# Delta-rule stage: hinted loops over whole heads, k·state and k-transpose in one product, deferred output product, decay operand on ScalarE

### Which function is being tuned?

```python
# H, DK, DV, M = 8, 64, 64, 8
def step(S, inp):
    q_t, k_t, v_t, b_g, b_beta = inp
    S = S * jnp.exp(b_g)[..., None, None]
    kv = jnp.einsum('mbhk,mbhkv->mbhv', k_t, S)
    dv = (v_t[None] - kv) * b_beta[..., None]
    S = S + k_t[..., :, None] * dv[..., None, :]
    o_t = jnp.einsum('mbhk,mbhkv->mbhv', q_t, S)
    return (S, o_t)
_, ys = jax.lax.scan(step, S0, (qt, kt, vt, gt, bt))
o = jnp.einsum('tmbhv,hm->bthv', ys, mode_w)     # modes mixed by softmax weights
o = o * gate                                     # gate = sigmoid(x @ Wg)
return o.reshape(B, T, H * DV) @ Wo
```

### What does the change do?

Five edits, all in the delta-rule stage:

- PE, DVE, ACT, POOL and SP loop over heads with a flag that hints the back edge. PE, DVE, ACT and POOL then have the 4 blocks of a head unrolled in the body (8 trips, 7 for SP as before).
- The state tiles hold an identity beside the state, so one product with 128 columns gives both k·state and k turned; in the first chunk of a block only k is turned. ACT copies k from there, for the present chunk, into one buffer instead of two. It waits for DVE's read of the same bank.
- The output product of an iteration moves behind s3.
- The product with Wo for a block and the addition into x move into the first chunk of the next block; a last one stands behind the loop.
- `masks` moves from POOL (one 128x256 operation) to ACT (four 128x64 operations), at the head of ACT's iteration.

```diff
...
-kt = [sb(f"kt{i}", [P, U, C]) for i in range(2)]
-st = [sb(f"state{i}", [P, U, DV]) for i in range(2)]
+kt = sb("kt", [P, U, C])
+st_eye = [sb(f"state{i}", [P, U, 2, DV]) for i in range(2)]
+st = [t[:, :, 0, :] for t in st_eye]
 sg = sb("sg", [P, U, DV])
 r, u, u2 = sb("r", [P, U, DV]), sb("u", [P, U, DV]), sb("u2", [P, U, DV])
-arg_p, gram_p, inv_p, kt_p, su_p, w_p, o_p, x_bank = s.bank
+arg_p, gram_p, inv_p, ks_bank, su_p, w_p, o_p, x_bank = s.bank
+ks_p = ks_bank[:, :].rearrange("p (u w c) -> p u w c", u=U, w=2)
 y_p = su_p
 x_p = x_bank[:, :].rearrange("p (m a t) -> p m a t", m=2, a=SB)
 kg_p = su_p[:, U * DV:2 * U * DV].rearrange("p (u w) -> p u w", u=U)
...
+def hinted(eng, end):
+    return nc.Fori(0, end, engines=[eng.engine], hint_back_edge=True)
 @block.sync
 def _(sp):
...
                 last = mm(out[rows, i * C:(i + 1) * C], lhsT[rows, i, :], rhs[rows, i, :], start=start, stop=stop)
         return last
-    def back_ks(g, c, slot):
-        stood(std, g * (CB - 1) + c)
-        quads(su_p, kq[:, slot, :, :], st[c % 2]).then_inc(ksp, 1)
+    def back_ks(n, g, c, slot):
+        pe.wait_ge(ktd, n)
+        if c > 0:
+            stood(std, g * (CB - 1) + c)
+        else:
+            stood(kgd, g * (CB - 1))
+        for i in range(U):
+            for rows in halves:
+                if c == 0:
+                    last = mm(ks_p[rows, i, 1, :], kq[rows, slot, i, :], s.c("eye2")[rows, :], start=True, stop=True)
+                else:
+                    last = mm(ks_p[rows, i, :, :].rearrange("p w c -> p (w c)"), kq[rows, slot, i, :],
+                              st_eye[c % 2][rows, i, :, :].rearrange("p w c -> p (w c)"), start=True, stop=True)
+        last.then_inc(ksp, 1)
     def turn_qt(h, group, slot):
         if slot % CB in (0, CB // 2):
...
         stood(wait, h + 1)
         quads(inv_p, qt, term).then_inc(done, 1)
-    def turn_k(h, slot):
-        stood(ktd, h)
-        for i in range(U):
-            for rows in halves:
-                last = mm(kt_p[rows, i * C:(i + 1) * C], kq[rows, slot, i, :], s.c("eye2")[rows, :], start=True, stop=True)
-        last.then_inc(ktp, 1)
     def back_q(n, c, slot):
         stood(qgd, n + 1)
         for i in range(U):
...
     def back_s(n, g, c):
         pe.wait_ge(ktd, n + 1)
         stood(u2d, g * (CB - 1) + c + 1)
-        quads(su_p, kt[c % 2], u2).then_inc(sup, 1)
+        quads(su_p, kt, u2).then_inc(sup, 1)
     def decays(e, group, c):
...
         last.then_inc(argd, 1)
     def back_y(g):
-        pe.wait_ge(ogd, g + 1)
-        pe.wait_ge(wo_in, g * 32 + 32)
-        pe.wait_ge(yd, g)
+        if not (isinstance(g, int) and g < 0):
+            pe.wait_ge(wo_in, g * 32 + 32)
+        pe.wait_ge(ogd, g + 2)
         for i in range(TB):
             last = mm(y_p[:, i * P:(i + 1) * P], og[:, i * P:(i + 1) * P], wo[:, :], start=True, stop=True)
         last.then_inc(yp, 1)
...
         slot = par * CB + c
         hslot, eslot = (slot + 1) % RING, (slot + LAG) % RING
         hgroup = g + (c + 1) // CB
-        if back and c > 0:
-            back_ks(g, c, slot)
+        if back:
+            back_ks(n, g, c, slot)
         if horners:
             turn_qt(h, hgroup, hslot)
...
         if back:
             back_w(n, g, c)
+        if back and c == 0:
+            back_y(g - 1)
         if horners:
             horner(qtd, h, dd[:, hslot % CB, :, 0, :], s1p)
-            turn_k(h, hslot)
         if back:
             if c > 0:
                 back_q(n, c, slot)
...
                 back_s(n, g, c)
         if horners:
             horner(s1d, h, s1, s2p)
-        if back:
-            back_o(n, c, slot)
         decays(e + 1, g + 2, c)
         if horners:
             horner(s2d, h, s2, s3p)
-        if back and c == CB - 1:
-            back_y(g)
+        if back:
+            back_o(n, c, slot)
     pe.wait_ge(ready0, 2)
     for n in range(FIRST, 0):
         iteration(n // CB, n // CB % 2, n % CB, False, n == -1, n > FIRST)
-    with pe.Fori(0, H * B // 2) as gg:
-        for par in range(2):
+    with hinted(pe, H) as head:
+        for i in range(B):
             for c in range(CB):
-                iteration(gg * 2 + par, par, c, True)
+                iteration(head * B + i, i % 2, c, True)
+    back_y(H * B - 1)
 @block.scalar
 def _(act):
     A = nc.scalar.activation
-    def k_turned(h, par):
-        act.wait_ge(ktp, h + 1)
-        A(kt[par][:, :, :], units(kt_p), ACT.Copy).then_inc(ktd, 1)
+    def k_turned(n, g, c):
+        act.wait_ge(ksp, n + 1)
+        if c > 0:
+            act.wait_ge(kgd, g * (CB - 1) + c)
+        A(kt[:, :, :], ks_p[:, :, 1, :], ACT.Copy).then_inc(ktd, 1)
     def back_u(n, head, g, c):
         act.wait_ge(wp, n + 1)
...
         last.then_inc(dkd, 1)
         A(dq[:, :, :].rearrange("p u c -> p (u c)"), arg_p[:, U * C:2 * U * C], ACT.Exp).then_inc(dqd, 1)
+    def masks(e):
+        if not (isinstance(e, int) and e <= 0):
+            stand(act, argd, e, act_stood)
+        for i in range(U):
+            last = A(gm[:, i, :], s.c("upto"), ACT.Copy, scale=s.logdec[:, bass.ds(e, 1), i:i + 1].rearrange("p o u -> p (o u)"))
+        last.then_inc(gmd, 1)
     def fresh_x(G):
         A(x_p, s.c("eye16").rearrange("p (a t) -> p a t", t=SB).unsqueeze(1).broadcast_to([P, 2, SB, SB]), ACT.Copy).then_inc(xid, 1)
...
     def iteration(g, head, par, c, back):
         n = g * CB + c
+        masks(n + LAG + 1)
         if (back or g == -1) and c == 6:
             fetch_d(g + 1, not back)
-        if back or c == CB - 1 and n == -1:
-            k_turned(n + 1, (c + 1) % 2)
         if back:
+            k_turned(n, g, c)
             back_u(n, head, g, c)
         if back or g == -1:
             if c == 1:
...
     act.wait_ge(ready0, 2)
     for n in range(FIRST, 0):
         iteration(n // CB, 0, n // CB % 2, n % CB, False)
-    with act.Fori(0, H) as head:
-        with act.Fori(0, B // 2) as pair:
-            for par in range(2):
-                for c in range(CB):
-                    iteration(head * B + pair * 2 + par, head, par, c, True)
+    with hinted(act, H) as head:
+        for i in range(B):
+            for c in range(CB):
+                iteration(head * B + i, head, i % 2, c, True)
 @block.gpsimd
 def _(pool):
...
         last.then_inc(rot2, 1)
         pool.wait_ge(rot2, e + 1)
         before(pool, gramd, e)
-        before(pool, ktp, e - RING + 1)
-        if c > 0:
-            before(pool, ksp, g * (CB - 1) + c)
+        before(pool, ksp, e - RING + 1)
         q = RING + slot % 2
         TTT(kq[:, slot:q + 1:q - slot, :, :], t1[:, :, :, :], t2[:, :, :, :], ALU.add).then_inc(rotd, 1)
-    def masks(e):
-        before(pool, argd, e)
-        TTT(gm[:, :, :], per_unit(s.c("upto")), scalars(s.logdec, e), ALU.mult).then_inc(gmd, 1)
     def decayed_q(e, slot, n):
...
         e = n + LAG
         if back and 0 < c < CB - 1:
             stand(pool, std, g * (CB - 1) + c, pool_stood)
-            TTT(sg[:, :, :], st[c % 2][:, :, :], scalars(s.gam, n), ALU.mult).then_inc(sgd, 1)
-        masks(e + 1)
+            TTT(sg[:, :, :], st[c % 2], scalars(s.gam, n), ALU.mult).then_inc(sgd, 1)
         if back or e >= 0:
             decayed_q(e, (par * CB + c + LAG) % RING, n)
...
     G.memset(dd[:, :, :, :, :].rearrange("p c u w t -> p (c u w t)"), 0.0).then_inc(zeroed, 1)
     G.memset(qlog[:, :, :, :].rearrange("p c u t -> p (c u t)"), 0.0).then_inc(zeroed, 1)
-    G.memset(sg[:, :, :], 0.0).then_inc(ready0, 1)
+    G.memset(og[:, :], 0.0).then_inc(ready0, 1)
     pool.wait_ge(ready0, 2)
     for n in range(FIRST, 0):
         iteration(n // CB, n // CB % 2, n % CB, False)
-    with pool.Fori(0, H * B // 2) as gg:
-        for par in range(2):
+    with hinted(pool, H) as head:
+        for i in range(B):
             for c in range(CB):
-                iteration(gg * 2 + par, par, c, True)
+                iteration(head * B + i, i % 2, c, True)
 @block.vector
 def _(v):
...
         return src[:, bass.ds(e, 1), :].rearrange("p o u -> p (o u)").unsqueeze(2).broadcast_to([P, U, DV])
     def back_r(n, g, c):
-        v.wait_ge(ksp, g * (CB - 1) + c)
-        TTT(kg_p, units(su_p), scalars(s.gcol, n), ALU.mult).then_inc(kgd, 1)
+        v.wait_ge(ksp, n + 1)
+        TTT(kg_p, ks_p[:, :, 0, :], scalars(s.gcol, n), ALU.mult).then_inc(kgd, 1)
         for part in range(2):
             if c == max(PART[part].start, 1):
                 v.wait_ge(v_in[part], g * V_IN + V_IN)
...
     LATE_SUB = {2: (1, 4), 3: (5, 8), 4: (9, 12)}
     V.tensor_copy(identb[:, :], s.c("eye2"))
+    for t in st_eye:
+        V.tensor_copy(t[:, :, 1, :], per_unit(s.c("eye2")))
+    v.sem_inc(ogd)
     V.tensor_copy(pick[:, :], s.c("pick"))
     V.tensor_scalar(hide[:, :, :], per_unit(s.c("upto")), 1.0, 30000.0, ALU.subtract, ALU.mult).then_inc(ready0, 1)
     v.wait_ge(ready0, 2)
+    def add_y(g, bi):
+        yv = y_p[:, :].rearrange("p (t d) -> p t d", d=D)
+        v.wait_ge(yp, g + 2)
```

(37 more changed lines are left out.)

### Where does the old version spend its time?

The page is one execution under the profiler, slowest core; times in us unless marked ns, Lnnn a source line. Parts: engine busy times, 40 slices in busy tenths (PEclk is TensorE's granted clock), DMA queues, the critical chain, the costliest instruction groups (busy, mean ns, idle before and its releaser), DMA issues. The chain is left out here.

```text
span 3406.8 us, 130602 instructions
## 1 busy us (share of the span) xinstructions
PE 2627.9 (77%) x50267; PEld 2244.5 (66%) x50267; DVE 1808.2 (53%) x4523; ACT 1098.5 (32%) x3772; POOL 1624.6 (48%) x1718
## 2 busy tenths in 40 slices
PE   4824888888888888888888888888822279879997
PEld 3303778877877777787787787788711158855554
DVE  5632556555555655565565565556566646633333
ACT  2732333333333332333333333333312136522221
POOL 0208666666666666666666666666600025500000
PEclk7967999999999999999999999999956589979999
DMA  1373332332232233233333323231200000000000
GB/s 46 148 206 78 52 72 49 55 80 49 55 75 55 49 66 65 50 68 64 57 61 65 59 50 75 53 54 31 39 7 0 0 14 0 0 20 19 18 18 12
DMA packets 565676, 173.55 MB, mean 51 GB/s; under 512 B 479392, under 2 KB 540480, under 8 KB 564544
## 3 DMA queue, kind: packets, MB, share of 16 engines
q1 hardware_dynamic: 495360, 160.76, 21.7%
q10 hardware_dynamic: 69696, 4.33, 1.4%
HBM read 107.83 MB, written 57.15 MB: 48 GB/s over the span
## 5 line engine op out<-in xcount | busy, mean ns | idle before, releaser
L1132 POOL TENSOR_TENSOR t<-qk,tab 128x512 f32<-128x512 f32 x544 | 680.2, 1272 | 8.5 <-DMA qk<-qk_d 8.5
L1068 ACT ACTIVATE dk<-bank,lnb 128x64 f32<-128x64 f32 x1088 | 253.3, 315 | 540.4 <-PE bank L992 526.2
L1050 ACT ACTIVATE kt<-bank 128x256 f32<-128x256 f32 x257 | 98.9, 385 | 953.3 <-PE bank L956 793.2
L1141 POOL TENSOR_TENSOR kq<-t 128x512 f32<-128x512 f32 x272 | 344.6, 1267 | 90.2 <-POOL t L1132 45.3
L911 PE MATMUL bank<-s,qt 64*64 64x64 f32 x8224 | 360.9, 222 | 14.7 <-DVE s L1213 11.8
L911 PEld LDWEIGHTS bank<-s,qt 64*64 64x64 f32 x8224 | 330.4, 139 | 36.7 <-issue 21.4
L932 PE MATMUL bank<-kq 64*64 64x128 f32 x4336 | 314.3, 283 | 33.6 <-POOL kq L1141 20.6
L1204 DVE TENSOR_TENSOR ma<-bank,dk 128x512 f32<-128x512 f32 x271 | 187.3, 691 | 203.2 <-PE bank L932 170.7
L1146 POOL TENSOR_TENSOR gm<-const,logdec 128x256 f32<-128x256 f32 x272 | 167.0, 614 | 264.0 <-PE bank L992 261.8
L1153 POOL TENSOR_TENSOR qg<-kq,dq 128x256 f32<-128x256 f32 x271 | 197.5, 729 | 190.3 <-issue 189.6
L932 PEld LDWEIGHTS bank<-kq 64*64 64x64 f32 x4336 | 259.9, 142 | 41.0 <-issue 41.0
(11 more groups left out here) (348 smaller groups left out, 5804.7 us busy)
## 6 DMA issues: line engine op xcount, KB each, us to landing
d_img<-xblk SPq DMA_DIRECT2D x33, 512.0 KB, 2.6
tab<-tab_d SPq DMA_DIRECT2D x128, 128.0 KB, 3.1
qk<-qk_d SPq DMA_DIRECT2D x128, 128.0 KB, 2.8
qk<-qk_d SPq DMA_DIRECT2D x256, 64.0 KB, 2.4
dd<-d_img SPq DMA_DIRECT2D x396, 32.0 KB, 2.7
tab_d<-proj_tab SPq DMA_DIRECT2D x32, 384.0 KB, 6.4
m_img<-ma SPq DMA_DIRECT2D x264, 32.0 KB, 2.4
mblk<-m_img SPq DMA_DIRECT2D x33, 256.0 KB, 3.1
```

Source lines behind the costliest of these rows:

```text
L1068: last = A(dk[:, i, :], arg_p[:, i * C:(i + 1) * C], ACT.Exp, bias=s.lnb[:, bass.ds(e, 1), i:i + 1].rearrange("p o u -> p (o u)"))
L1132: last = TTT(dst[:, :, :, :], qk[:, :, part, t].unsqueeze(2).broadcast_to([P, 2, U, C]), tab[:, part, :, t].unsqueeze(1).broadcast_to([P, ...
L1141: TTT(kq[:, slot:q + 1:q - slot, :, :], t1[:, :, :, :], t2[:, :, :, :], ALU.add).then_inc(rotd, 1)
```

### What were the times without the change?

| What | Value |
|---|---|
| Median of 3 runs | 3386.48 us (3373.28 to 3389.03) |
| Profiled execution, its own time | 3408.66 us |
| Its span in the trace | 3406.8 us |
| Mean granted PE clock, whole span | 0.915 |
| Delta-rule stage: first to last product on the state | 357.1 to 2468.4 us |
| Stretch 1000 to 2400 us (21 blocks): PE busy, granted clock | 1181.96 us, 0.96 |
| Same stretch: DVE, ACT, POOL busy | 794.81, 441.56, 929.10 us |

### Did it help?

The edit saved 0.58% of the run time.

The changed kernel takes 3363.67 us (median of 20 runs, 3354.45 to 3380.62), the kernel before 3385.76 us in the same rounds: a ratio of 0.9942, 95% interval 0.9928 to 0.9957. That is 20 to 22 us faster, where 133 us were forecast, and outside the stated range. The profiled execution took 3368.95 us, 5 us above its median; that of the kernel before took 3408.66 us, 23 us above. So the two traces differ by some 18 us more than the times do, and no row tells where these lie.

A forecast was written before the change was run, and what follows sets the result against it. The prediction took PE to bound the delta-rule stage, with its idle time to be won: 65 + 100 - 32, about 133 us off 3386, gives 3253 us, range 3185 to 3335.

The forecast's parts named there:

- product order: Delta-rule chunks: the deferred output product fills PE's waits, about 150 us, a third comes back, 100 us remain.
- PE's idle time is what can be won, and the merged product hardly shortens its work: Delta-rule stage: PE busy 1181.96 of 1400 us; idle time between products can be won, the merged k product hardly helps.
- Edges, 65 us: PE's loop edges cost about 5 us plus 1; 15 become 7, hint hides part: 50 to 85 us saved, 65 taken.
- About 150 us, 0.6 us in each chunk, for the inverse and for ACT's u: In each of 256 chunks PE's waits for the inverse and ACT's u get filled, some 0.6 us, about 150 us.
- A third of the 150 us comes back, 50 us: s3 following s2 closely waits for DVE, and the DRAM round trip in sixth and seventh chunks: a third returns, 100 us remain.
- the way to slower: ACT's masks and k copy delay state update 0.5 us a chunk, block ends 2.5 us: about 3430 us; slower 0.08.
- The block's end, 1 us each, 32 us: At block ends gating (0.69 us) delays the inverse and DVE's x steps precede u2: 1 us a block, 32 us lost.

### Why was the prediction wrong?

**The main cause.** The change won what its waits promised and lost it on new ones: PE stood 168 us less ahead of the output product and of turn_qt (the first product of the inverse), and 165 us more ahead of the state update and of s3 (the last one). Some 18 of the 168 us are loop edges. The largest single loss, 70 us ahead of the state update, is the copy of k on ACT. In the kernel before it was made for the next chunk, a chunk ahead of its use; now it is made for the present chunk and stands, once a block, behind ACT's fetch of the inverse blocks. With the copy and u put ahead of the fetch, and nothing else altered, the changed kernel fell from 0.9942 to 0.9804 of the time before, about 47 us; that wait was gone, though 54 us more of waiting for the blocks themselves (60.3 against 6.3 us) came in its place, and the stops at the loop edges and inside products shrank too. With the product with Wo in another bank and DVE's two steps for x moved behind the step that the state update needs, it fell to 0.9877, and with the output product back between s2 and the decays to 0.9854. Looping over heads alone, with none of the other parts, gave 0.9906: the measured gain is about that of the loops, and no gain of the other parts together is seen.

**Step by step.** The forecast was a sum, 65 us from loop edges, 100 us from product order, less 32 us at the blocks' ends, from 3386 to 3253 us.

- *PE's idle time is what can be won, and the merged product hardly shortens its work.* Right. Back-to-back work fell by 50 us of 1564, and that includes less time at the lower clock.
- *Edges, 65 us.* Twice too high in the time: with the loops alone altered the kernel took 3352.78 us, 30 to 32 us less. An edge cost 5.9 us, as read, and 8 of them went, but the 7 that remain still cost 5.1 us each; the hint, which was to hide part of them, hid nothing that shows (the stops at the 7 edges are 24.4 us with it and 26.2 us without).
- *About 150 us, 0.6 us in each chunk, for the inverse and for ACT's u.* The sum was right, 45 + 105 = 150 us, by luck in part: the wait for u was read as one of every chunk, but 57 of its 105 us were in one chunk of eight, where u stood behind ACT's fetch. Moving the output product does not shorten that fetch.
- *A third of the 150 us comes back, 50 us.* This is the step that failed. 133 us came back: 63 us more ahead of s3, a wait that was named, and 70 us in the seventh chunk, where the state update now waits for the copy of k behind the same fetch. The copy of k was named only in the way to slower, at 0.5 us in every chunk; it came as up to 3.4 us once a block, since I did not follow ACT's order through the fetch in the seventh chunk, where the kernel before already shows ACT idle for 4.73 us ahead of its copy of k.
- *The block's end, 1 us each, 32 us.* Right in kind and too small in the waits: both causes named are there. PE waits 32 us more ahead of the state update in the first chunk, where DVE's two steps for x stand ahead of u2, which the state update reads (with them moved the kernel gained 22 us), and 24 us ahead of turn_qt, where the gating stands ahead of the inverse. Counted by periods the net loss is 0.5 us: in blocks without an edge the last one fell from 7.6 to 6.8 us and the first rose from 7.4 to 8.7 us.

**Was the deferral of the output product needed?** No. With it undone the changed kernel took 3336.71 us, a ratio of 0.9854, 0.9% less. The k product with 128 columns takes 0.88 us from start to start where k·state took 0.47, and so covers most of DVE's addition for the inverse by itself; the deferral then uncovers the addition for s2: PE stood 78 us ahead of s3 with it and 35 without.

**What stays open.** Three waits taken away one by one (the copy of k, the steps for x, the deferral) gave 1.4, 0.65 and 0.9%, but together, with the output product kept late in a block's first chunk, 1.9% (0.9751; 0.9716 to 0.9786) and not 2.9%. Part of the gap can be the base: the changed kernel ran on other chips than these, and without the hint it gave 0.9899, against which the three gains would be 1.0, 0.2 and 0.5%. The traces speak for a real gap all the same: the stage got 57, 29 and 28 us shorter one by one and 66 us with all three. The trace with all three shows DVE's wait for the blocks from DRAM at 65.6 us (45.3 in the kernel before, 21.9 in the changed kernel, 40.1 with the output product early alone) and PE's for the inverse blocks at 34.8 us (6.3 in the changed kernel). That a fixed round trip, which faster chunks run into, explains the missing part is not shown. Even this kernel is short of the forecast, a ratio of 0.961. What the move of the decay operand to ACT and the merged k product cost or give by themselves was not run.

### What carries over to other kernels?

An engine that works in order and also issues transfers holds up everything behind its wait for them, as ACT did here, idle for 6.88 us at one fetch. Before an operation is moved to it, or made just in time where it was made early, follow that engine's order through the rarest stage of the loop, not through the usual one. And when a wait is filled by moving work, look at what that work covered in its old place: here the same 0.47 us of products covered DVE's addition for s2. Ask too in which chunks a wait lies before it is spread over all of them: here more than half of the wait for u was in one chunk of eight, behind a fetch that the change left in place. Price the loop's edge from the trace, and take a reordering on trust only when each wait it opens has been priced in the same way.

### What did the runs show of the hardware that was not expected?

**Stalls inside a product.** PE stands still 203 us in the stage between instructions of one and the same product, which no semaphore separates. In the kernel after, 146 such gaps of over 0.3 us (median 1.0, longest 2.3 us) lie in the stage, and 113 of the 145 distances between them are within 2 of a multiple of 256 PE instructions; in the kernel before it is 126 of 177. Queue q8 for instructions brings 5.96 MB in 364 packets, 16 KB each. This is one, a product cut in two:

```profile
1338.75 0.41 PE L916 MATMUL bank<-r,inv 64*64 64x64 f32 x7
1339.95 0.50 PE L916 MATMUL bank<-r,inv 64*64 64x64 f32 x9 [0.79 <-issue]
```

The Trainium skill, page "Runtime: NRT & Kernel Launch", section "Instruction fetch mechanics", says that instructions come in blocks of 256 and that crossing a block's end is mostly hidden. The distances agree with the first. On the second, the stage holds some 84,500 matmuls and weight loads, about 330 times 256, so with 146 gaps more than half of the crossings show none; but those that show cost up to 2.3 us, and idle time inside products sums to 203 us, a tenth of the stage.

**A loop's edge, and what follows.** At an edge of the kernel after PE stops for 3.65 us and the next products are slow:

```profile
1380.40 0.66 PE L978 MATMUL bank<-ma,u 64*64 64x64 f32 x16
1384.72 1.12 PE L929 MATMUL bank<-const,kq 64*64 64x64 f32 x16 [3.65 <-issue]
...
1386.45 1.95 PE L949 MATMUL bank<-kq 64*64 64x128 f32 x16
```

The view by stretches (us of the stretch, busy time of PE, PEld, DVE, ACT, POOL, then the granted clock) has:

```profile
1376.00:1381.00 5.00, 4.76 (x118) 4.08 (x114) 2.30 (x5) 2.15 (x10) 3.53 (x3) 1.00 0.49 47
1381.00:1385.00 4.00, 0.34 (x9) 0.31 (x8) 1.02 (x2) 1.42 (x6) 3.17 (x3) 0.85 0.33 85
1385.00:1392.00 7.00, 6.64 (x88) 6.26 (x85) 2.02 (x4) 0.38 (x1) 1.27 (x1) 0.60 0.35 94
```

Granted 1.00 of 2.4 GHz up to the edge and 0.60 in the 7 us after it, so mostly the lower level of 1.2 GHz. The gram product takes 1.95 us there and 1.07 elsewhere: the stop is paid a second time. Over all 7 edges the period behind one takes 9.55 us in the mean, where the same period without an edge takes 8.76. The same page of the Trainium skill says that a taken branch to a page that is not at hand breaks the fetch of instructions in sequence and stalls; PE's stop at each of the 7 edges, 24.4 us in all, agrees. The stop shown is 3.65 us, where one at an edge of the kernel before is 2.74 us, so the body twice as long did not make an edge cheaper, and the hint by 0.3 us at most. With the copy of k ahead of ACT's fetch the same 7 stops took 13.0 us; no run shows why.
